# Layer norm and weight products placed earlier in the setup of a two-layer graph convolution

**Profiler page.** The page is one execution under the profiler, slowest core; times in us unless marked ns, Lnnn a source line. Parts: engine busy times, 40 slices in busy tenths (PEclk is TensorE's granted clock), DMA queues, the critical chain, the costliest instruction groups (busy, mean ns, idle before and its releaser), DMA issues.

```text
span 93.4 us, 3108 instructions; the slowest of 8 cores (92.1 to 93.4 us)
## 1 busy us (share of the span) xinstructions
PE 86.1 (92%) x1272; PEld 73.7 (79%) x1272; DVE 57.3 (61%) x228; ACT 40.0 (43%) x84; POOL 21.0 (23%) x52
## 2 busy tenths in 40 slices
PE   0798889899996999999999999999999999999990
PEld 0232456888873999999999849868999999999990
DVE  2006888999977956798989856413496095504211
ACT  4200298997745920164102279489264063300000
POOL 3000314447500399840002008124000000000000
PEclk9999999999999999999999999999999999999999
DMA  0929999981000000000000000000000000000331
GB/s 2 252 114 341 321 323 310 336 300 42 7 0 0 0 7 0 0 11 0 0 11 0 0 0 11 0 0 0 7 0 0 7 0 0 7 0 0 88 90 54
DMA packets 3326, 6.16 MB, mean 66 GB/s; under 512 B 368, under 2 KB 1648, under 8 KB 3312
## 3 DMA queue, kind: packets, MB, share of 16 engines
q1 hardware_dynamic: 3168, 5.70, 20.8%
q10 hardware_dynamic: 144, 0.26, 0.7%
HBM read 5.44 MB, written 0.52 MB: 64 GB/s over the span
## 4 chain that ended last, share of the span: by engine, by line
PE 70%; DVE 16%; DMA 8%; ACT 2%; issue 1%; DVEq 0%; ACTq 0%
DVE ATl L777 9%; PE psW L532 9%; PE psW L535 8%; PE psW L533 8%; DMA x_in<-in_x_dram 8%; PE psT L535 5%; PE psT L533 5%; PE psT L532 5%; PE psY L532 4%; PE psY L535 4%; PE psY L533 4%; DVE bn L706 2%; PE psY L547 2%; PE psW L409 2%; DVE gmax L760 2%; PE psY L553 1%
## 5 line engine op out<-in xcount | busy, mean ns | idle before, releaser
L532 PE MATMUL psW<-Zh,ATh 128*128 128x128 f16 x132 | 24.0, 219 | 0.0
L535 PE MATMUL psW<-Zl,ATh 128*128 128x128 f16 x132 | 24.0, 219 | 0.0
L533 PE MATMUL psW<-Zh,ATl 128*128 128x128 f16 x132 | 24.0, 219 | 0.0
L532 PEld LDWEIGHTS psW<-Zh,ATh 128*128 128x128 f16 x132 | 12.9, 98 | 0.1
L535 PEld LDWEIGHTS psW<-Zl,ATh 128*128 128x128 f16 x132 | 12.9, 98 | 0.1
L533 PEld LDWEIGHTS psW<-Zh,ATl 128*128 128x128 f16 x132 | 12.9, 98 | 0.0
L474 PE MATMUL psW<-idle_src,ident_bf 128*128 128x512 bf16 x30 | 10.1, 476 | 3.0 <-ACT ident_bf L346 3.0
L533 PE MATMUL psT<-Zh,ATl 128*128 128x128 f16 x72 | 12.5, 219 | 0.0
L535 PE MATMUL psT<-Zl,ATh 128*128 128x128 f16 x72 | 12.5, 219 | 0.0
L532 PE MATMUL psT<-Zh,ATh 128*128 128x128 f16 x72 | 12.5, 219 | 0.0
L777 DVE SCALAR_TENSOR_TENSOR ATl<-A,scale,ATh 128x640 f16<-128x640 f32 (+3 forms) x16 | 12.0, 758 | 0.0
(11 more groups left out here) (194 smaller groups left out, 207.6 us busy)
## 6 DMA issues: line engine op xcount, KB each, us to landing
A<-in_adj_dram SPq DMA_DIRECT2D x6, 512.0 KB, 10.5
A<-in_adj_dram SPq DMA_DIRECT2D x4, 256.0 KB, 12.8
out_dram<-result SPq DMA_DIRECT2D x8, 64.0 KB, 1.6
w_in<-in_L_gnn_weight_dram SPq DMA_DIRECT2D x1, 448.0 KB, 15.0
x_in<-in_x_dram ACTq DMA_DIRECT2D x1, 256.0 KB, 7.3
x_in<-in_x_dram SPq DMA_DIRECT2D x1, 256.0 KB, 7.1
w_in<-in_L_gnn_Ws_dram SPq DMA_DIRECT2D x1, 192.0 KB, 8.2
bias_b<-in_L_gnn_bias_dram SPq DMA_DIRECT2D x1, 64.0 KB, 14.7
```

Source lines behind the costliest of these rows:

```text
L532: nc.tensor.matmul(y_tile(p, t), h, z[:, k, :], start=first, stop=False)
L533: nc.tensor.matmul(y_tile(p, t), l, z[:, k, :], start=False, stop=False)
L535: last = nc.tensor.matmul(y_tile(p, t), h, zl[:, k, :], start=False, stop=(k == M - 1 and (p != 2 or t % 2 == 1)))
```

**Starting point.**

| | before |
|---|---|
| time, median of 3 runs | 94.85 us (94.65 to 94.89) |
| the profiled execution | 95.12 us, span 93.4 us on its slowest core (cores 92.1 to 93.4) |
| PE busy | 86.1 us, 92% |
| DVE busy | 57.3 us, 61% |
| ACT busy | 40.0 us, 43% |
| POOL busy | 21.0 us, 23% |
| granted TensorE clock | 0.999 to 1.0 on every core |
| DVE waiting for the first x | 6.4 us, until 7.9 us |

**Computes.**

```python
h = relu(layernorm(x))                       # x: (8, 1024, 128)
A = adj with a zero diagonal                 # adj: (1024, 1024)
L = -D^-1/2 A D^-1/2                         # D: row sums of A
T1 = L h;  T2 = 2 L T1 - h
x = x + h Ws[0] + T1 Ws[1] + T2 Ws[2] + bias
h = relu(layernorm(x))
# weight_1 holds seven 128x128 matrices; both adjacency inputs are adj
x = x + h W[0] + sum over j = 1..3 of adj^j h (W[j] + W[j+3])
return x
```

**Patch.** The layer-norm factors are computed ahead of the first block's maximum. The eight normalised tiles are made by ScalarE (0, 1), GpSimd (2 to 4) and VectorE (5 to 7), where ScalarE and VectorE made them before. All eight transposes stand ahead of the second gram, and the first relu evacuation moves from ScalarE to VectorE. The weight products stand among the grams and degrees instead of the zero matmuls behind the first total, and all second products stand ahead of the first adjacency product. GpSimd scales the weights after its tiles. ScalarE copies G earlier. Both halves of x are issued by SyncE, where ScalarE issued the second.

```diff
--- before.py
+++ after.py
@@ -41,6 +41,7 @@
 SCALE_BYTE = 102.4
 ROOT_BYTE = 94.9
 HEAD = 5
+XN_ACT, XN_POOL, XN_DVE = (0, 1), (2, 3, 4), (5, 6, 7)
 BATCHES = ((0,), (1,), (2,), (3,), (4,), (5,), (6,), (7, 8))
 
 
...
@@ -204,7 +205,9 @@
             def load_block(r):
                 sp.dma_start(A32[:, r, :, :].rearrange("p k i -> p (k i)"), adj_t[r]).then_inc(adj_landed[r], 16)
 
-            sp.dma_start(x_in[:, 0:Q, :], x[:, 0:Q, :]).then_inc(x_landed[0], 16)
+            for a in range(2):
+                sp.dma_start(x_in[:, tiles(a).start:tiles(a).stop, :],
+                             x[:, tiles(a).start:tiles(a).stop, :]).then_inc(x_landed[a], 16)
             load_block(0)
             sp.dma_start(wcat[0][:, :, :], w0).then_inc(w0_landed, 16)
             for r in range(1, M - 2):
@@ -240,6 +243,11 @@
                 pool.wait_ge(at_lo_head, r + 1)
                 zero_diagonal(AZl[:, r, :], ATl[:, r, r, :], zd_lo)
 
+            pool.wait_ge(ln_shift, 1)
+            for t in XN_POOL:
+                nc.gpsimd.tensor_scalar(xn[:, t, :], x_in[:, t, :], rstd[:, t:t + 1], shift[:, t:t + 1],
+                                        ALU.mult, ALU.add).then_inc(xn_pool, 1)
+
             pool.wait_ge(w0_landed, 16)
             nc.gpsimd.tensor_tensor(wcat[0][:, 1, :], wcat[0][:, 1, :], wcat[0][:, 0, :], ALU.subtract).then_inc(w0_ready, 1)
             pool.wait_ge(w0_ready, 1)
@@ -305,9 +313,9 @@
                 nc.scalar.activation(ATh[:, r, r, :], A32[:, r, r, :], ACT.Copy,
                                      scale=scale[:, slot(r):slot(r) + 1]).then_inc(diag_hi, 1)
 
-            def transposed(call, ps):
-                act.wait_ge(xT_done, call + 1)
-                nc.scalar.activation(hT[:, half(call)], ps[:, :], ACT.Relu, scale=1 / H_SCALE).then_inc(hT_hi, 1)
+            def transposed(ps):
+                act.wait_ge(xT_done, 2)
+                nc.scalar.activation(hT[:, half(1)], ps[:, :], ACT.Relu, scale=1 / H_SCALE).then_inc(hT_hi, 1)
 
             def transposed_hi(call, ps):
                 act.wait_ge(xT_done, call + 1)
@@ -339,27 +347,23 @@
                 nc.scalar.activation(HV[:, t, :, :].rearrange("p v f -> p (v f)"), HV_BANKS[t % 3][:, :], ACT.Copy,
                                      scale=wback1[:, :]).then_inc(hv_copied, 1)
 
-            act.dma_start(x_in[:, Q:M, :], x[:, Q:M, :]).then_inc(x_landed[1], 16)
             act.wait_ge(consts, 7)
             nc.scalar.activation(first_root[:, :], seed[:, :], ACT.Sqrt)
             act.wait_ge(ident_made, 2)
             nc.scalar.activation(ident_bf[:, :], ident[:, :], ACT.Copy).then_inc(ident_made, 1)
             deviation(0, slice(0, M))
+            normalise(0, x_in, XN_ACT)
             adjacency_hi(0)
-            normalise(0, x_in, range(3, 6))
+            transposed(psW[3])
             adjacency_hi(1)
-            transposed(0, psW[2])
             adjacency_hi(2)
-            normalise(0, x_in, range(6, 7))
+            g_to_sbuf(0)
             adjacency_hi(3)
-            normalise(0, x_in, range(7, M))
             adjacency_hi(4)
-            transposed(1, psW[3])
+            g_to_sbuf(1)
             adjacency_hi(5)
             adjacency_hi(6)
             adjacency_hi(7)
-            g_to_sbuf(0)
-            g_to_sbuf(1)
             last_diagonal_hi()
             act.wait_ge(root_in_ready, 1)
             nc.scalar.activation(root[:, :], root_in[:, :], ACT.Sqrt).then_inc(root_ready, 1)
@@ -444,7 +448,7 @@
 
             def state_weights(out_ps, t, blocks):
 
-                pe.wait_ge(hT_hi, t // Q + 1)
+                pe.wait_ge((hT_first, hT_hi)[t // Q], 1)
                 return nc.tensor.matmul(out_ps, hT[:, node_tile(t)], wcat[0][:, blocks, :].rearrange("p k o -> p (k o)"),
                                         start=True, stop=True)
 
@@ -479,6 +483,8 @@
 
             def second_product(t):
 
+                if t >= 2:
+                    pe.wait_ge(hT_hi, 1)
                 return state_weights(HW_BANKS[t // 2][:, t % 2 * 2 * F:(t % 2 + 1) * 2 * F], t, slice(1, 3))
 
             def second_products(i):
@@ -542,7 +548,7 @@
                 if t >= 3:
                     pe.wait_ge(hv_copied, t - 2)
                 pe.wait_ge(w_lo, 1)
-                pe.wait_ge(hT_hi, t // Q + 3)
+                pe.wait_ge(hT_hi, t // Q + 2)
                 h, ps = hTh[:, node_tile(t)], HV_BANKS[t % 3][:, :]
                 nc.tensor.matmul(ps, h, Wh[:, :], start=True, stop=False)
                 nc.tensor.matmul(ps, h, Wl[:, :], start=False, stop=False)
@@ -578,62 +584,57 @@
             adjacency_gram(0)
             keep_clock_up(psW[0], 2)
             batch_total(0)
-            keep_clock_up(psW[0], 4)
+            keep_clock_up(psW[0], 3)
+            pe.wait_ge(xn_act, len(XN_ACT))
+            pe.wait_ge(xn_pool, 2)
+            norm_transposes(0, psW[2])
+            pe.wait_ge(xn_pool, len(XN_POOL))
+            pe.wait_ge(xn_first, 1)
+            norm_transposes(1, psW[3])
             adjacency_gram(1)
-            keep_clock_up(psW[0], 3)
-            batch_total(1)
-            pe.wait_ge(xn_first, 1)
-            pe.wait_ge(xn_act, 1)
-            norm_transposes(0, psW[2])
-            keep_clock_up(psW[0], 1)
-            adjacency_gram(2)
-            keep_clock_up(psW[0], 2)
-            batch_total(2)
-            keep_clock_up(psW[0], 2)
             pe.wait_ge(w0_ready, 2)
             first_products(0)
-            adjacency_gram(3)
-            split_degrees(0)
-            batch_total(3)
             first_products(1)
-            adjacency_gram(4)
-            split_degrees(1)
-            batch_total(4)
+            batch_total(1)
             first_products(2)
             first_products(3)
+            adjacency_gram(2)
+            second_product(0)
+            batch_total(2)
+            split_degrees(0)
+            second_product(1).then_inc(hw_done, 1)
+            adjacency_gram(3)
+            first_products(4)
+            first_products(5)
+            batch_total(3)
+            split_degrees(1)
+            second_product(2)
+            adjacency_gram(4)
+            first_products(6)
+            first_products(7)
+            batch_total(4)
+            split_degrees(2)
+            second_product(3).then_inc(hw_done, 1)
             adjacency_gram(5)
-            pe.wait_ge(xn_act, 5)
-            norm_transposes(1, psW[3])
             batch_total(5)
-            split_degrees(2)
+            split_degrees(3)
             adjacency_gram(6)
             gram_of([wcat[0][:, i, :] for i in range(NB[0])], gram_bank(M)).then_inc(gram, 1)
-            split_degrees(3)
             batch_total(6)
-            second_product(0)
+            split_degrees(4)
+            second_product(4)
             adjacency_gram(7)
-            split_degrees(4)
-            first_products(4)
+            second_product(5).then_inc(hw_done, 1)
             batch_total(7)
-            first_products(5)
-            first_products(6)
-            first_products(7)
             split_degrees(5)
-            second_product(1).then_inc(hw_done, 1)
-            second_product(2)
+            second_product(6)
             split_degrees(6)
-            second_product(3).then_inc(hw_done, 1)
             split_degrees(7)
-            second_product(4)
-            second_product(5).then_inc(hw_done, 1)
             pe.wait_ge(f_col, 1)
             nc.tensor.matmul(f_ps, ones_bf[:, :], squares_bf[:, 1:2, 1], start=True, stop=True).then_inc(f_sum, 1)
-            second_product(6)
-
-            for t in (0, 1):
-                product(0, t, [0])
             second_product(7).then_inc(hw_done, 1)
-            for k in range(1, M):
+
+            for k in range(M):
                 for t in (0, 1):
                     product(0, t, [k])
             product(0, 2, range(M))
@@ -660,9 +661,9 @@
                     product(p, t, range(M))
 
             product_behind(1, 3, M - 1)
-            pe.wait_ge(xn_act, M - 2)
+            pe.wait_ge(xn_act, len(XN_ACT) + 1)
             pe.wait_ge(xn_dve, 1)
-            pe.wait_ge(xn_pool, 1)
+            pe.wait_ge(xn_pool, len(XN_POOL) + 1)
             norm_transposes(2, psW[0])
             product(1, M - 1, range(M))
             pe.wait_ge(diag_lo, 1)
@@ -673,9 +674,9 @@
             hv_products(2)
             hv_products(3)
             column_of_product(0)
-            pe.wait_ge(xn_act, M - 1)
+            pe.wait_ge(xn_act, len(XN_ACT) + 2)
             pe.wait_ge(xn_dve, 2)
-            pe.wait_ge(xn_pool, 2)
+            pe.wait_ge(xn_pool, len(XN_POOL) + 2)
             norm_transposes(3, psW[1])
             column_of_product(1)
             column_of_product(2)
@@ -735,7 +736,7 @@
 
             def transposed_lo(call, ps):
                 h = half(call % 2)
-                dve.wait_ge(hT_hi, call + 1)
+                dve.wait_ge(hT_hi, call)
```

(10 more changed lines are left out.)

**Outcome.** Slower: a run takes 4.8% more time than it did.

| | before | after |
|---|---|---|
| time, median | 94.78 us (94.65 to 94.89) | 99.34 us (99.14 to 99.66) |
| ratio | | 1.048, 95% interval 1.045 to 1.052 |
| span, slowest core; all cores | 93.4; 92.1 to 93.4 us | 97.8; 95.2 to 97.8 us |
| granted TensorE clock, by core | 0.999 to 1.0 | 0.948 to 0.982 |

What follows compares the result with a forecast made beforehand. VectorE was taken to set the pace until the first products, then packed TensorE. The terms 1.8 + 1.6 - 0.5 - 0.45 gave 2.4 us, taken as 2.0 for overlap and sooner x: 96.9 us, between 95.0 and 98.2.

Steps and rivals of the forecast that it cites:

- things that hold up nothing: Zero matmuls behind the first total on TensorE: removing them was given no size in the sum.
- The step that was too small: the rows: Rows behind the first low part: TensorE's 1.37 us against VectorE's 0.87, up to 0.45 in each of four; 1.6 in sum.
- slack: VectorE in the rows: about 0.5 us that it had spare, used up against TensorE's longer work and subtracted.
- The start: Up to the first low part: norm factors ahead of the first maximum put it at 15.3 us, 1.8 later.
- The prediction's case for a faster kernel: Whole kernel: x about 1.5 us sooner, TensorE keeps ahead, 0.49 us gained, 94.2 us; chance of faster 0.16.
- the product inside the first adjacency products: TensorE's packed part: the last second product, 0.49 us on the chain, is taken out; 0.45 subtracted in the sum.

**Why the prediction was wrong, and where it was right.**

The direction was right; the size was not: about 2 us more was forecast, at most 98.2 us, and the kernel took 99.34, which is 4.56 more.

**The main cause.** The change puts the weight products into the rows of the setup. This stretches the rows by a loop of waits between TensorE and VectorE, and it empties the later stretch, up to the first adjacency product, in which these products stood before, so that TensorE's clock falls to half. Both were shown by undoing them. With zero matmuls in the idle time and the other work in its order, the clock stayed at full speed and the kernel took 96.93 us: 2.4 of the 4.56 us are the clock. With the second products also moved back behind the rows (and eight zero matmuls for the 13), it took 95.71 us: 1.2 us more are the loop, at full clock. The 0.9 us that are left were not taken apart; in that kernel the rows still took 1.72 us and the last one 2.37, against 1.64 and 1.77 before. The gains do not simply add: with only the gram put ahead of the degrees and the second product, the same work took 96.70 us at a mean clock of 0.962 to 0.982, and 96.06 us with zero matmuls as well, which then also stood on the chain.

**The step that was left out: the clock.** The prediction had no term for the clock, and it took the zero matmuls away as things that hold up nothing. On the slowest core before they did stand on the chain that ended last, with 1.09 us (0.21, 0.43 and 0.45 us, from 13.97 to 15.66 us); the change put weight products in their place. They are not what kept the clock up later, either: the last of them started at 13.4 to 15.1 us over the eight cores before, and from 12 to 15 us TensorE was busy 2.65 to 2.94 us before and 2.85 to 2.88 after. What the later stretch lost are the weight products themselves, the last four first products and most of the second ones. From 27 to 30 us TensorE was busy 2.29 us before and 1.29 after on the slowest cores. Before, all cores had the clock at 0.999 or 1.0 of 2.4 GHz. After, it was at 0.5 from about 30 to 37 us on the slowest core, which is 1.2 GHz, and from 33 to 36 us it did 31 matmuls, where it had done 56. The distance between two 128-wide matmuls is 0.11 us in the low stretch and 0.056 in the others, and added work alone, in the run with zero matmuls, kept the clock at full speed. The Trainium skill, "TensorE: Matmul & The Clock Gate", Part 1: The HAM clock gate, says "the default state is throttled, and activity releases the throttle". The trace agrees, at the start of the span too: the first zero matmuls of 512 columns are 0.43 us apart and those behind the first gram 0.21, although the profile's clock row reads 1.0 in both. The clock cost more than that one stretch on the core shown: another low stretch from about 23.3 to 26.7 us made the last row's second product 0.98 us and not 0.54, and its gram 0.85 and not 0.47.

**The step that was too small: the rows.** The prediction saw that degrees, second product and gram stand behind one low part, and set their 1.37 us against the 0.87 of the first piece of a low part on VectorE. That is 0.50 a row; it wrote 0.45 for each of four rows, which is 1.8 us, and added 1.6, less 0.5 us of slack. The loop was real, but it is longer: the maximum and the second piece of the low part also belong to it, and it has to be set against VectorE's whole row of 1.64 us. Measured on the chain, a row is 0.54 (second piece of the low part) + 0.33 (last part of the degrees) + 0.54 (second product) + 0.47 (gram) + 0.29 (maximum), with the waits between them 2.24 us, against 1.64 before: 0.60 a row. Even rows without a second product take 1.72. In the kernel with zero matmuls, at full clock, the way from the first low part to the first adjacency product was 18.2 us (13.13 to 31.31), against 16.0 before (13.53 to 29.52): 2.2 us, where the prediction had 1.1 net.

**The start: sized from the core with the latest x.** The prediction put the first low part 1.8 us later, at 15.3, since it counted the norm factors from the x that the slowest core before had only at 7.9 us. The work it added up was sized about right: the evacuation took 0.68 us for the 0.6 forecast, and the two weight products 0.50 for 0.58. But after the change the variances of x were ready at 6.2 to 7.5 us on every core, and the first low part started at 12.74 on the slowest, 0.8 us sooner than on the slowest before and not 1.8 later. The eight cores tell more than the one: before, the variances were ready at 6.3 to 6.5 us on four of them, at 8.4 to 9.8 on three, and at 10.15 on the slowest, and the median start of the first low part was 12.75 us before and 12.75 after. With x alone issued by SyncE, in the kernel before, it was 12.2 us (one profiled run of each). The longer way from the first maximum to the first low part (3.1 us before, 3.9 after, on the slowest cores) used up what x gave. The prediction's case for a faster kernel had x about 1.5 us sooner, which came true on the slowest core; that TensorE would keep ahead did not.

**Right: the product inside the first adjacency products.** It was to give back 0.45 us. From the first adjacency product to the second layer's weight gram it took 5.00 us before (29.52 to 34.52) and 4.51 in the kernel with zero matmuls (31.31 to 35.82): 0.49. With the clock at half it took 6.65 on the slowest core after (31.90 to 38.55).

**The sum at full clock**, from the slowest core with zero matmuls to that before: 0.4 sooner at the first low part, 2.2 later through the rows, 0.5 back in the first products, and 0.44 lost between the second layer's weight gram and the last result on VectorE (56.60 us before, 57.04 with zeros). Together 1.7 us, as the two spans, 95.2 and 93.4, are 1.8 apart. The last term was not foreseen, and no run takes it apart: the traces show TensorE waiting 0.3 us for ScalarE's copy of the second layer's weight product on every core of the kernel after and of that with zero matmuls, and on none of that before. Why ScalarE is later there stays open. That the kernel loses 2.15 us at full clock, close to the 2.0 forecast, is luck: the start was forecast 1.8 us later and came sooner, the rows cost twice the 1.1 forecast, and the loss at the end was not in the sum.

**What to carry to other kernels.**

Before moving work into a gap, follow the whole loop that it joins: from the instruction through every engine that waits for it, back to itself. Its length, not the free time of the engine that gets the work, is the new time of a row. Before moving work to an earlier place out of a later stretch, or taking idle matmuls away, look at what TensorE has to do in each stretch up to the next dense one, since the clock at half is paid there. And read a term from all cores, not from the slowest alone: what delays that one may be missing from the others.

**What the runs showed of the hardware.**

- The clock can differ between cores that run the same program on the same die. With the second products moved back, cores 1 and 6 kept 1.0 and had spans of 92.9 and 93.0 us, while core 2 had 0.929 and 96.8 us, its clock at half from about 20 to 34 us.
- At the start of the span the profile's clock row does not show the half rate. In the kernel before, the first zero matmuls of 512 columns are 0.43 us apart from 3.4 to 6.4 us, with a granted clock of 1.00 in the row; one at 13.97 us takes 0.21 us on the chain.
- Where the halves of x were issued by SyncE and ScalarE, the variances, which need both, were ready at 6.3 to 10.2 us over the cores of the one run profiled; with both on SyncE, at 6.2 to 7.5 us after the change, and at 6.2 to 7.7 in the kernel before with this part alone. The Trainium skill, "DMA: Bandwidth & Descriptors", Issuing engines are not separate DMA queues, says that issuing from several engines only saves the time that it takes to issue. The trace agrees as far as the saving goes: the second half is issued 0.4 us later (0.80 us before, 1.23 after). The spread of the landing is a thing that these runs show beside it.
- In the kernel before, x sooner alone was no gain (94.88 and 94.97 us against 94.77). On the slowest core the next limit was the landing of the adjacency blocks: TensorE waited 0.6 us for the last of them at 22.3 us.
